# TensorE's order of shapes in two attention stages, a last stage routed by group, and first loads inside the first stage

### Which function is being tuned?

```python
def _L0_attn_ref(x, w_kv_down, w_kv_up, w_q, w_out):      # 16 heads of 64, causal
    kv = (x @ w_kv_down) @ w_kv_up
    k, v = (kv[..., :HD], kv[..., HD:])
    q = (x @ w_q).reshape(Bx, Tx, N_HEAD, HEAD_SIZE)
    ...
    att = jnp.einsum('bqhd,bkhd->bhqk', q, k) * scale
    att = jax.nn.softmax(jnp.where(causal, att, -jnp.inf), axis=-1)
    y = jnp.einsum('bhqk,bkhd->bqhd', att, v)
    return y.reshape(Bx, Tx, HD) @ w_out

def _L1_attn_ref(src, in_proj_weight, in_proj_bias, out_proj_weight, out_proj_bias):
    qkv = jnp.einsum('sbf,pf->sbp', src, in_proj_weight) + in_proj_bias
    ...
    attn = jax.nn.softmax(jnp.einsum('nsd,ntd->nst', q, k), axis=-1)
    out = jnp.einsum('nst,ntd->nsd', attn, v)
    ...
    return out @ out_proj_weight.T + out_proj_bias

def _L3_ffn_ref(x, router_w, wg_r, wu_r, wd_r, wg_s, wu_s, wd_s):   # 16 routed experts, 2 shared
    out = jnp.einsum('tnm,nmd->td', jax.nn.silu(gs) * us, wd_s)     # gs, us: flat @ wg_s, wu_s
    probs = jax.nn.softmax((flat @ router_w).astype(jnp.float32), axis=-1)
    weights, indices = jax.lax.top_k(probs, TOP_K)                  # TOP_K = 2
    weights = weights / (weights.sum(axis=-1, keepdims=True) + 1e-09)
    comb = jnp.sum(jax.nn.one_hot(indices, N_ROUTED) * weights[..., None], axis=1)
    h = jax.nn.silu(g) * u * comb[:, :, None]                       # g, u: every expert
    return out + jnp.einsum('tem,emd->td', h, wd_r)
```

### What does the change do?

Three parts. In both attention stages TensorE's step begins with the transposes, before the scores; in `att1` the transposes and what follows them run one step later, and the projection of values goes ahead of that of queries and keys (on ScalarE, too, the copy of values goes ahead of the exponential). The last stage is a function of its own: routing is done for each group of four tiles inside the loop, ScalarE shares the normalisation with GpSimd, and the routing weights are spread on separate PSUM banks. The first loads are issued inside the first stage's block, the input in two pieces, and the constants are waited for where they are first used.

```diff
 attention_layer, TensorE
             pe.wait_ge(wk_ready, 2)
+            pe.wait_ge(x_in[0], 16)

             for g in range(FIRST, LAST):
+                if 0 <= g - 3 < G:
+                    n = g - 3
+                    pe.wait_ge(p_ready, n + 1)
+                    if due(count := n):
+                        pe.wait_ge(pt_ready, count)
+                    if n == 0:
+                        pe.wait_ge(*const_in)
+                    for c in range(W // P):
+                        for h in range(2):
+                            mm = nc.tensor.transpose(T[:, h, c * P:(c + 1) * P], E[:, n % NE, h, c * P:(c + 1) * P], k["ident"])
+                    mm.then_inc(t_done, 1)
                 if 0 <= g < G:
...
                     mm.then_inc(s_done, 1)
-                if 0 <= g - 3 < G:
-                    n = g - 3
...
-                    mm.then_inc(t_done, 1)
                 if 0 <= g - 4 < G:
...
+                    if n == 2 * NSTEP:
+                        pe.wait_ge(x_in[1], 16)
 window_attention_layer
         for g in range(FIRST, G):
+            if values_at(g) is not None:
+                fills.append((v_ready, g + 2))
             if g + 1 < G:
                 fills += [(qk_ready, 2 * g + 3), (qk_ready, 2 * g + 4)]
-            if values_at(g) is not None:
-                fills.append((v_ready, g + 2))
 TensorE
             for g in range(FIRST, LAST):
+                if 0 <= g - 3 < G:
+                    n = g - 3
+                    pe.wait_ge(p_ready, n + 1)
...
+                    for c in range(4):
+                        mm = nc.tensor.transpose(T[:, c, :], E[:, n % NE, c, :, :].rearrange("q p k -> q (p k)"), k["ident"])
+                    mm.then_inc(t_done, 1)
                 if 0 <= g < G:
                     pe.wait_ge(qk_ready, 2 * g + 2)
...
-                if 0 <= g - 2 < G:
-                    n = g - 2
...
-                    mm.then_inc(t_done, 1)
-                if 0 <= g - 3 < G:
-                    n = g - 3
+                if 0 <= g - 4 < G:
+                    n = g - 4
...
                     mm.then_inc(av_done, 1)
+                if values_at(g) is not None:
...
+                    for p in range(2):
+                        mm = nc.tensor.matmul(pj[HALF * p:HALF * p + HALF, f % 2, :], xT_in[:, x0:x0 + HALF],
+                                              w_v[:, p * 512:(p + 1) * 512], start=True, stop=True, skip_group_check=True)
+                    mm.then_inc(v_done, 1)
                 if g + 1 < G:
...
                         mm.then_inc(qk_done, 1)
-                if values_at(g) is not None:
...
-                    mm.then_inc(v_done, 1)
 build
-                with nc.Block() as block:
-                    @block.sync
-                    def _(sp):
-                        for n, t in const.items():
-                            sp.dma_start(t[:], dram[n]).then_inc(const_in, 16)
-                        sp.dma_start(xT[0][:, :], dram["xT"]).then_inc(x_in[0], 16)
...
-                        sp.wait_ge(const_in, 16 * len(CONST))
+                def first_loads(act_eng):
+                    w0.load(act_eng)
+                    w.load(act_eng)
+
+                def loads(sp):
+                    half = 2 * NS
+                    sp.dma_start(xT[0][:, 0:half], dram["xT"][:, 0:half]).then_inc(x_in[0], 16)
+                    for n in sorted(const, key=lambda n: n not in ("ident", "later_keys")):
+                        sp.dma_start(const[n][:], dram[n]).then_inc(const_in, 16)
+                    sp.dma_start(xT[0][:, half:], dram["xT"][:, half:]).then_inc(x_in[1], 16)
+                    sp.dma_start(x_tok[:, :, :], dram["x_tok"]).then_inc(x_in[2], 16)
...
+            last_ffn_layer(nc, "ffn3", xT[1], x_tok, k, w.sem["ffn3"], w.count["ffn3"], w.tile["f3_gate"][:, :], w.tile["f3_up"][:, :],
+                           w.tile["f3_down"], w.tile["f3_select"][:, :, :], ACT.Silu, out)
 last_ffn_layer, TensorE (PER = 5, N = 40)
+            logits(0)
+            pe.wait_ge(hi_ready, 1)
+            pe.wait_ge(lo_ready, 1)
+            pe.wait_ge(sel_ready, 1)
+            for n in range(N + 2):
+                g, r = n // PER, n % PER
+                if n < N:
+                    b = n % 2
+                    first_col, second_col = (1024, 1152) if r == 0 else ((r - 1) * P, 512 + (r - 1) * P)
...
+                    if due(count := n - 1):
+                        pe.wait_ge(h_ready, count)
+                    for ps, start in ((gate_ps, first_col), (up_ps, second_col)):
+                        cols = slice(start, start + P)
+                        nc.tensor.matmul(ps[:, b, :], w_hi[:, cols], x_hi[:, g % 2, :], start=True, stop=False)
+                        nc.tensor.matmul(ps[:, b, :], w_hi[:, cols], x_lo[:, g % 2, :], start=False, stop=False)
+                        mm = nc.tensor.matmul(ps[:, b, :], w_lo[:, cols], x_hi[:, g % 2, :], start=False, stop=True)
+                    mm.then_inc(up_done, 1)
+                    if r > 0:
+                        if r == 1:
+                            pe.wait_ge(cT_lo_ready, g + 1)
+                        nc.tensor.matmul(bc_ps[:, r % 2, :], sel[:, r - 1, :], cT_hi[:, g % 2, :], start=True, stop=False)
+                        nc.tensor.matmul(bc_ps[:, r % 2, :], sel[:, r - 1, :], cT_lo[:, g % 2, :], start=False, stop=True)\
+                          .then_inc(bc_done, 1)
+                    if r == 3 and g + 1 < NG:
+                        logits(g + 1)
+                if 0 <= n - 2 < N:
+                    i = n - 2
+                    g2, r2 = i // PER, i % PER
+                    pe.wait_ge(h_ready, i + 1)
...
+                    for tile in range(G4):
+                        mm = nc.tensor.matmul(out_ps[:, g2 % 2, tile, :], HT[:, i % 3, tile * P:(tile + 1) * P], w_down[:, chunk, :],
+                                              start=(r2 == 0 and tile == 0), stop=(r2 == PER - 1), skip_group_check=True)
+                    mm.then_inc(down_done, 1)
+                if n < N and r == 0:
+                    pe.wait_ge(comb_ready, g + 1)
...
+                    for tile in range(G4):
+                        mm = nc.tensor.transpose(bc_ps[0:E, 1, tile * P:(tile + 1) * P], comb[:, tile, :], k["ident"])
+                    mm.then_inc(cT_done, 1)
 ScalarE
+            for n in range(N):
...
+                nc.scalar.activation(G[:, n % 2, :], gate_ps[:, n % 2, :], act).then_inc(g_ready, 1)
...
+                if r == 3 and g + 1 < NG:
+                    exponentials(g + 1)
+                if r == 4 and g >= 1:
+                    normalise(g - 1)
 VectorE
+                if r == 2 and g >= 1:
+                    finish_group(g - 1)
+                if r == 3 and g + 1 < NG:
+                    route_first(g + 1)
+                if r == 4 and g + 1 < NG:
+                    route_second(g + 1)
```

More of the change, by code:

```diff
@@ L1243, in attention_layer @@
 def attention_layer(nc, stage, causal, xT_in, xT_out, x_tok, k, w_sem, w_count, w_q, w_k, w_v, w_out, mask, fold=None, biases=None,
-                    x_in=None):
+                    x_in=None, const_in=None, loads=None):
     NI, G = NT // 2, NT // 2 * NSTEP
@@ L1317, in _ @@
             pe.wait_ge(w_sem, w_count)
-            if x_in is not None:
-                pe.wait_ge(x_in[0], 16)
             if fold is not None:
@@ L1387, in _ @@
                     f = fills.index((v_ready, g // 2 + 1))
+                    if i == 2 and tile == half == 0:
+                        pe.wait_ge(x_in[1], 16)
                     if g == 0 and fold is not None:
@@ L1437, in _ @@
                 if 0 <= g < G:
+                    if g == 0:
+                        dve.wait_ge(*const_in)
                     dve.wait_ge(s_done, g + 1)
@@ L1481, in _ @@
                     if x_in is not None and i == 0:
-                        dve.wait_ge(x_in[1], 16)
+                        dve.wait_ge(x_in[2], 16)
                     nc.vector.tensor_tensor(R[:, :, :], tl[:, 0:2 * C].rearrange("p (t c) -> p t c", t=2), x_tok[:, 2 * i:2 * i + 2, :],
@@ L1495, in _ @@
         def _(act_eng):
+            loads[0](act_eng)
             if fold is not None:
@@ L1544, in _ @@
                       .then_inc(xtok_ready, 1)
+        @block.sync
+        def _(sp):
+            loads[1](sp)
         @block.gpsimd
         def _(pool):
+            pool.wait_ge(*const_in)
             for g in range(FIRST, LAST):
@@ L1658, in _ @@
             for g in range(FIRST, LAST):
+                if 0 <= g - 3 < G:
+                    n = g - 3
+                    pe.wait_ge(p_ready, n + 1)
+                    if due(count := n):
+                        pe.wait_ge(pt_ready, count)
+                    else:
+                        pe.wait_ge(bias_ready, 2)
+                    for c in range(4):
+                        mm = nc.tensor.transpose(T[:, c, :], E[:, n % NE, c, :, :].rearrange("q p k -> q (p k)"), k["ident"])
+                    mm.then_inc(t_done, 1)
```

(38 more changed lines are left out.)

231 lines of the change are left out of this document (added).

### Where does the old version spend its time?

One profiled execution on the slowest core, in us unless ns is written; L12 is line 12 of the kernel. 1 busy time (PEld: TensorE's weight loads), 2 busy tenths in 40 slices (PEclk: granted clock), 3 DMA queues, 4 the chain that ended last, 5 costly groups with the idle time before them and its releaser, 6 DMA issues. The chain is left out here.

```text
span 2068.8 us, 39931 instructions
## 1 busy us (share of the span) xinstructions
PE 1760.4 (85%) x14208; PEld 1263.8 (61%) x14208; DVE 1073.8 (52%) x3392; ACT 864.0 (42%) x1849; POOL 857.6 (41%) x1273
## 2 busy tenths in 40 slices
PE   6999999999979899999998009994678965897698
PEld 4666766666657577777777007883465643665476
DVE  4766676766636555555553202335674341343554
ACT  3656666666625343434342003333652324442221
POOL 1444443444425444444443573446555453024032
PEclk9999999999979899999998559996777986997799
DMA  7000000000030000000001112213300220000000
GB/s 284 1 2 1 1 1 2 1 1 2 1 129 0 1 2 2 2 2 2 2 2 3 35 59 59 59 44 97 113 2 29 77 81 0 0 1 1 0 21 21
DMA packets 56744, 59.18 MB, mean 29 GB/s; under 512 B 20786, under 2 KB 50771, under 8 KB 55523
## 3 DMA queue, kind: packets, MB, share of 16 engines
q1 hardware_dynamic: 48898, 40.45, 6.4%
q0 software_dynamic: 6656, 13.74, 2.0%
q10 hardware_dynamic: 1008, 2.56, 0.3%
HBM read 40.90 MB, written 23.28 MB: 31 GB/s over the span
## 5 line engine op out<-in xcount | busy, mean ns | idle before, releaser
L1554 POOL TENSOR_TENSOR att_E<-att_E,att_rec 128x256 f32<-128x256 f32 x128 | 78.6, 614 | 333.7 <-DVE att_rec L1475 333.7
L1447 DVE CUSTOM_DVE_ANT_0 att_E<-att_S,later_keys 128x128 f32<-128x128 f32 (+1 forms) x512 | 152.3, 354 | 93.9 <-PE att_S L1345 89.8
L1518 ACT ACTIVATE att_E<-att_E,att_mx 128x128 f32<-128x128 f32 (+1 forms) x512 | 189.3, 443 | 5.2 <-DVE att_mx L1447 5.2
L1134 DVE TENSOR_TENSOR ffn_H<-ffn_up_ps,ffn_G 128x704 f32<-128x704 f32 (+1 forms) x72 | 56.9, 791 | 248.2 <-ACT ffn_G L1023 242.4
L1511 ACT ACTIVATE att_PT<-att_T 128x768 f32<-128x768 f32 x128 | 103.8, 811 | 171.9 <-PE att_T L1355 171.9
L1201 POOL DMA_INDIRECT back<-ffn_YS,ffn_XG x112 | 107.5, 960 | 144.4 <-DVE ffn_YS L1149 126.7
L1849 POOL TENSOR_TENSOR att_E<-att_E,att_mx 128x512 f32<-128x512 f32 x64 | 66.8, 1043 | 176.2 <-DVE att_mx L1758 174.3
L954 PE MATMUL ffn_up_ps<-w_f_up,ffn_XGT 128*128 x368 | 131.9, 498 | 3.8 <-DVE ffn_H L1134 2.6
L1555 POOL TENSOR_TENSOR att_E<-att_E,att_rec 128x512 f32<-128x512 f32 x128 | 133.3, 1041 | 0.0
L1023 ACT ACTIVATE ffn_G<-ffn_up_ps 128x704 f32<-128x704 f32 (+1 forms) x72 | 48.8, 677 | 176.6 <-PE ffn_up_ps L954 176.6
L1466 DVE COPY att_QK<-att_pj 128x512 f32<-128x512 f32 x128 | 88.5, 691 | 62.4 <-PE att_pj L1382 62.4
(11 more groups left out here) (346 smaller groups left out, 4195.5 us busy)
## 6 DMA issues: line engine op xcount, KB each, us to landing
ffn_XG<-rows SPq DMA_DIRECT2D x112, 65.0 KB, 1.8
ffn_XS<-back SPq DMA_DIRECT2D x24, 256.0 KB, 5.2
rows<-in_f_pad SPq DMA_DIRECT2D x1, 4680.0 KB, 28.6
w_f_up<-in_f_up SPq DMA_DIRECT2D x1, 2816.0 KB, 11.7
rows<-in_f_pad SPq DMA_DIRECT2D x1, 2600.0 KB, 35.4
w_f_up<-in_f_up SPq DMA_DIRECT2D x1, 2304.0 KB, 8.2
xT_a<-in_xT SPq DMA_DIRECT2D x1, 2048.0 KB, 10.8
x_tok<-in_x_tok SPq DMA_DIRECT2D x1, 2048.0 KB, 15.2
```

Source lines behind the costliest of these rows:

```text
L1447: nc.vector.tensor_tensor_reduce(E[:, g % NE, h, cols], S[:, h, cols], hidden, 1.0, 3e38, ALU.add, ALU.min, mx[:, g % 2, h, q:q + 1]).then ...
L1518: ex = nc.scalar.activation(e, e, ACT.Exp, bias=mx[:, g % 2, h, q:q + 1], scale=-1.0)
```

### How fast was the old version?

| | us |
|---|---|
| median of 3 runs | 2071.56 (2066.96 to 2076.12) |
| profiled execution, its own time | 2070.61 |
| its span | 2068.8 |
| TensorE busy over the span | 1760.4 (85%) |
| TensorE's first matmul, after a wait for `xT_a<-in_xT` | 17.25 |
| `att0`, stretch 25 to 590: TensorE busy; granted clock | 562.47 of 565; 1.00 |
| `att1`, stretch 708 to 1108: TensorE busy; granted clock | 398.57 of 400; 1.00 |
| `ffn3`, stretch 1898 to 1939: TensorE busy; granted clock | 20.63 of 41; 0.54 |
| `ffn3`, stretch 1939 to 2069: TensorE busy; granted clock | 120.40 of 130; 0.96 |
| VectorE, ScalarE, GpSimd busy in `att0`'s stretch | 385.66, 353.11, 236.00 |
| VectorE, ScalarE, GpSimd busy in `att1`'s stretch | 234.49, 162.56, 172.22 |

### What was predicted before the run?

The prediction took TensorE to bound both large attention stages, so only shortening its own sequence counts there. Gains of 22 + 17 + 17 + 1 + 6 = 63 us from 2071.6 gave 2008 us, range 1990 to 2035.

### Faster or slower?

The edit saved 3.2% of the run time.

The changed kernel takes 2003.67 us (median of 4 runs; 2002.65 to 2005.79) against 2072.47 us for the kernel before (4 runs) on the same chip: a ratio of 0.9675, 95% interval 0.9659 to 0.9692. The forecast was 2008 us. The profiled execution spans 2002.4 us against 2068.8 us, 66.4 us less.

| stretch | before | after | difference |
|---|---|---|---|
| start to the first scores of `att0` | 25.3 | 19.4 | -5.9 |
| first to last scores of `att0` | 552.3 | 535.3 | -17.0 |
| to the first scores of `att1` | 130.3 | 128.2 | -2.1 |
| first to last scores of `att1` | 393.0 | 371.8 | -21.2 |
| to the first logits of `ffn3` | 797.5 | 798.0 | +0.5 |

A forecast was written before the change was run, and what follows sets the result against it.

The forecast's parts named there:

- First attention stage, 22 us forecast: First attention stage: transposes right after the same-shaped projections remove one of four shape changes per step, 0.17 us x 128 = 22 us.
- 27 us less 10 us for a wait on VectorE: Second attention stage: 160 fewer shape changes at 0.17 us save 27 us; scores waiting for VectorE's copy cost 10 us.
- three where the output product runs (half of them): Second attention stage: two shape changes go in each of 64 steps, three in the half with the output product.
- 34 us earlier: Last stage: gate products start when the first group's split input is ready, 1904.6 instead of 1939.1 us, saving 34 us.
- 17 us back in the loop: Last stage: logits and transposes between the products cost about 1.3 + 0.8 us for each of eight groups, 17 us.
- 1 us at the end: End of the last stage: ScalarE takes half of the normalisation, saving 1 us.
- Head, 6 us: Kernel start: TensorE, which waited until 17.3 us for the whole 2 MB input, gains about 6 us from the changed loads.
- The way to be slower: Both attention stages: transposes wait for GpSimd, scores for VectorE, 0.5 us per step, 96 us against 63: 2105 us; slower 0.02.
- The sum of the forecast, 63 us: Whole kernel: gains of 22 + 17 + 17 + 1 + 6 = 63 us, from 2071.6 to about 2008 us.

### Why was the prediction right in its time, and where its terms were off?

The main cause of the gain is that TensorE, which is busy almost without a break in both large attention stages, changes the shape of its matmuls (the rows and columns of the array in use) less often. With only these two stages' orders put back, and the second stage's later step of transposes with them, the kernel took 2043.74 us against 2003.67 us: 40 us of the 69 us. The other 28 us are the last stage and the head, of which the last stage gives 20.7 us by the traces. With two changes of shape added per step of the first stage, and the same work, it took 2048.05 us, 0.17 us for each added change, at 577.9 us of TensorE busy in 578.6 us.

The Trainium skill, "TensorEngine Tiling (Array Packing)", section "Key Properties", says: "Changing tiling mode (not just tile) drains the TensorE". The traces agree: with another shape next, the weight loads wait until 0.07 us before the end of the matmuls ahead (in the kernel before, scores behind projections: 405.32 us against an end at 405.39 us). With the same shape next they start earlier: 0.37 us before that end where transposes follow projections in the first stage, 0.24 us before it where value products follow scores in the second. In the rows this shows as idle time of the weight loads, of 0.17 or 0.33 us in most places and 0.81 us behind the second stage's value projection, whose products stream 512 columns.

Point by point:

- **First attention stage, 22 us forecast from one change less per step at 0.17 us.** The stretch from first to last scores gave 17.0 us; each step of the steady part became 0.15 us shorter. The mechanism held, and the step that failed is the size of the term: it priced a change by one idle time of the weight loads, and that idle time is not the price. In the rows of a step these idle times sum to 1.00 us before and 0.67 us after, 0.33 us less, while the transposes' weight loads, which now begin under the projections, take 0.79 us in place of 0.64 us. With the transposes placed between value products and projections and no wait, also three changes, the idle times sum to 0.83 us and the step is 0.20 us shorter than before, 24.0 us over the stage. That 22 us lies between the two orders is chance.
- **Second attention stage, 27 us less 10 us for a wait on VectorE, net 17 us.** It gave 21.2 us. The count was wrong: "three where the output product runs (half of them)" missed that 58 of the 64 steps have a 128\*128 product behind the projections, the output product in 28 of them and a pair of transposes in 30, so three changes go in nearly all. A step with the output product shortened by 0.48 us, 0.16 us per change. The wait was foreseen, but smaller: in the steady part 28 steps have 0.37 us of idle time ahead of the scores where 0.17 us is the change itself, 0.2 us in place of 0.3 us. Over the stage the scores' weight loads wait 16.1 us for VectorE's copy in 36 steps, 10.0 us beyond 0.17 us each; before the change it was 4.9 us in 6 steps, 3.9 us beyond. So the new wait is about 6 us in place of 10 us. With only the values put back behind the projections the wait was gone and the stage still took 4.7 us more.
- **The later step of transposes and values was given no price, and has none of its own.** With the old order and the later step the stage took 392.2 us, against 393.0 us before, and the kernel 2026.36 us. Whether the new order needs the later step was not tried.
- **Last stage, 34 us earlier, 17 us back in the loop, 1 us at the end.** The first gate product comes 6.3 us after the first logits in place of 40.7 us, 34.4 us earlier. From there to TensorE's last product it takes 135.3 us in place of 120.4 us, 14.9 us and not 17 us, since the first group's logits lie ahead of the loop and only seven groups pay for them. The tail went from 9.3 to 8.2 us. Sum 20.7 us against 18 us; the last stage was not put back alone, this is read from the traces. A group takes 16.8 us against 14.75 us, 2.0 us more, close to the forecast 2.1 us, but its two parts were off in opposite ways. A chunk of 128 hidden units with the logits is 0.9 us longer (4.03 against 3.12 us) where 1.3 us was forecast: the logits have the 128\*128 shape of the down product that follows, so they bring none of the changes of shape counted for them. A chunk with the transposes of the routing weights is 1.0 us longer (3.28 against 2.27 us) where 0.8 us was forecast, and 0.4 us of it is a wait for the routing weights. The timeline has ScalarE's two table loads per group, 1.28 us each, ahead of it; that they cause the wait was not tried.
- **Head, 6 us.** It gave 5.9 us. TensorE starts at 10.2 us in place of 17.3 us, when the last of the first weights lands, 7.0 us earlier. The eight products ahead of the projections then take 6.4 us in place of 5.2 us, which takes 1.2 us back; why was not tried, and the granted clock is 1.00 in both. The changed loads were not run alone; this is read from the traces.
- **The way to be slower.** The forecast had the earlier transposes wait for GpSimd, and the scores for VectorE, 0.5 us in every step. In the changed kernel the transposes of the first stage waited 0.8 us for GpSimd in all, those of the second not at all, and the scores of the second stage have the 6 us named above. Such a wait is real in a nearby order, though: with the transposes behind the value products, the same number of changes, the kernel took 2059.18 us, because ScalarE's in-order queue reached the copy of the value products too late; TensorE waited 56.4 us for it. With that copy moved to the front of ScalarE's step, it took 2000.2 us.

The sum of the forecast, 63 us, came closer than its terms deserve: 5 us too much for the first stage, 4 us too little for the second and 3 us too little for the last stage cancelled in part. The profiled executions are 66.4 us apart and the medians 68.8 us.

### What carries over to other kernels?

Where TensorE is the bound and runs groups of small matmuls of different shapes, write the step as a ring of shapes and count the places where neighbours differ, the occasional products included; here each place cost 0.15 to 0.20 us, and the two stages have 192 steps. Take the price from two orders of the same work; the idle time of the weight loads gives its size only roughly. Then check what each moved group feeds: an engine that works its queue in order may stand at the moved result and hold back a copy that TensorE needs next, which cost 55 us here and was cured by reordering that queue. A phase that prepares all tiles, such as a routing, can go into the loop over groups even where it makes every group longer: 2.0 us per group against 34 us of a start that waited.

### What did the runs show of the hardware that was not expected?

- The pause at a change of shape shows in the weight loads, not in TensorE's busy time, which reads 552 of 552.3 us with four changes per step. A stage that looks full held another 17 us, and 24 us in the better of two orders, that a count of shapes finds.
- The same number of changes is not quite the same time: scores, value products, transposes, projections took 3.32 us a step, and transposes, scores, value products, projections 3.37 us; 528.3 against 535.3 us from the first to the last scores, of which 1.3 us is the first group of transposes and its wait, which fall into that stretch only in the second order. Why was not tried.
- Switching ScalarE from the exponential to the function of the gate costs little more than the table load in the last stage: in the changed kernel the load runs from 1923.67 to 1924.95 us, right behind an exponential that ends at 1923.66 us, and the next activation starts at 1924.97 us. The load for the way back runs from 1921.01 to 1922.29 us, under a wait: its exponential starts at 1923.40 us, when VectorE's result is there.
